# Two AdaLN-FFN layers on one core: x1b ahead of xq_lo, c_lo behind out_sum, the mixing products a step later, and a longer loop

## The chip, the core and the metric

The kernel runs on one core of a Trainium2 chip. The core has TensorE (PE, the matrix engine, with its weight loads as PEld), VectorE (DVE), ScalarE (ACT), GpSimd (POOL) and SyncE (SP), which issues DMAs. Each works through its own queue in order; semaphores tie the queues together. The metric is the time of one execution in microseconds, the median of several runs.

## What is computed

Two layers, each a residual with a feed-forward block, over x of shape (128, 32, 512), float32:

```
h   = gelu(gelu(cond @ W0 + b0) @ W1 + b1)
att = softmax(h @ W2 + b2)                        # 8 weights for each of 128 samples
y   = einsum('boi,bih->boh', att mixes 8 matrices of 32x32, x) + att @ bias_k
x   = x + y @ W_up.T + lora of the argmax expert of 4 (logits y @ gate_w.T + bias)

c   = conv1d(x, weight, 9 taps, 4 groups) + (cond @ c_weight.T)[:, :, None] + fside
x   = x + c @ W_base.T + b_base + lora of the top 2 of 8 experts, by softmax weight
```

## The kernel before

**Tiling.** The 128 samples of 32 rows are 32 tiles of 128 rows by 512 (NT = 32). Float32 products are made of a high and a low part: for an operand v, v_hi is a rounded copy that ScalarE makes, v_lo = v − v_hi comes from GpSimd or VectorE, and TensorE adds hi·hi, lo·hi and hi·lo. So y, xq and c each have a _hi and a _lo.

**Pipeline.** `body(i, par)` is one step, written for each engine. In step i the first layer of tile i is computed (up), the convolution and base matmuls of tile i−1, and the gate, delta and output of tile i−2. `iterate` writes out steps 0 to FIRST−1, loops over pairs of steps up to LAST, and writes out the rest up to step 33, where the pipeline drains. The order on each engine is that of the code; nothing is scheduled. The buffers y32, y_hi, y_lo, xq, xq_hi, xq_lo, x1p, prod, gsum, mix_w and the banks ps_turn, ps_ct, ps_conv exist once; x1b, xt and ot twice.

**One tile's way.** prod (GpSimd, `make_prod`, L332) weighs the 8 matrices; gsum (VectorE, `mix_sums`, L536, in two halves) sums them; mix_w (`mix_blocks`, L544, two halves) spreads them into a block matrix. TensorE's `mix` (L845) gives ps_mix, VectorE's `y_sum` (L554) y32, ScalarE y_hi (L437), GpSimd y_lo (L391; L359 for tile 0). TensorE multiplies with up_hi and up_lo in two halves (`up_half`, L804 for y_hi, L809 for y_lo). The half j = 1 also gives the gate's logits: VectorE's gl, max, max_index and zm (L702 to L714) pick the expert, `turn_z` (L825) turns zm on TensorE, `z_high` (L425) and `z_low` (L642) make zT, `lora_delta` (L833) adds it. `x1_sum` (L634) then makes x1p, from which two DMAs on SyncE and two on ScalarE's queue fill xq, and GpSimd makes x1b = x1p + b_base (L381). xq_hi is ScalarE's (L467), xq_lo GpSimd's (L376). The convolution is nine matmuls of 512 columns (L907): xq_hi by conv_hi (3), xq_hi by conv_lo (3), then, after a wait for xq_lo, xq_lo by conv_hi (3). `conv_out` (L432, four activations) makes c32, `turn_c` (L650) transposes it on VectorE, c_hi (L487) and c_lo (L737) split it. Base matmuls: L949 with c_hi, L954 with c_lo, for j = 0 and 1; the wait for c_lo stands ahead of L954 with j = 0. The second gate (L675 to L692) makes hw, `turn_hw` (L817) turns it into ps_turn, hT_hi (L471) and hT_lo (L627, `turned_low`) split it, six delta matmuls follow (L930), and `out_sum` (L660, two halves of 256 columns) adds x1b into ot, which SyncE stores.

**Head.** Before step 0 the weights are turned ("fills", L766): each is a set of transposes on TensorE, a high part on ScalarE (L420) and a low part on VectorE (L528). The fills of W_base stand in step 0 on TensorE and need four copies base_p by GpSimd, two at L356 and two at L363, from w_base in two loads; then a_p, g_p and b1m_t.

Of the kernel before, what the change touches and what calls it, by code (L numbers as in the profile page):

```python
# [39 lines left out]
def adaln_ffn(nc, x, cond, fside, W0, b0, W1, b1, W2, b2, wmix, bias_k, w_up, gate_w,  # L40
# [6 lines left out]
    with ExitStack() as ctx:  # L47
# [175 lines left out]
        FIRST, LAST = 4, NT - 4  # L223
# [89 lines left out]
        def _(pool):  # L313
# [46 lines left out]
            make_prod(2)  # L360
# [10 lines left out]
            def body(i, par):  # L371
                if once(i - 1):

                    pool.wait_ge(xqhi_done, i)
                    pool.wait_ge(xq_in, i * XQ)
                    pool.tensor_tensor(xq_lo[:], xq[:], xq_hi[:], ALU.subtract).then_inc(xqlo_done, 1)  # L376
                    if isinstance(i, int) and i == 1:
                        pool.wait_ge(in_rows, 32)
                    pool.wait_ge(x1_done, i)
                    after(pool, out_done, (i - 2) * 2)  # L380
                    pool.tensor_tensor(x1b[:, 1 - par].rearrange("p (m q) -> p m q", q=NQ),  # L381
                                       x1p[:].rearrange("p q m -> p m q"),
                                       bbase_s[:].rearrange("p (m q) -> p m q", q=NQ),
                                       ALU.add).then_inc(x1b_done, 1)
                if once(i + 3):
                    make_prod(i + 3)
                if once(i + 1):

                    pool.wait_ge(y32_done, i + 2)
                    pool.wait_ge(yhi_done, i + 2)  # L390
                    pool.tensor_tensor(y_lo[:], y32[:], y_hi[:], ALU.subtract).then_inc(ylo_done, 1)  # L391

# [3 lines left out]
        def _(act):  # L396
# [59 lines left out]
            def body(i, par):  # L456
# [11 lines left out]
                if once(i - 2):  # L468

                    act.wait_ge(ht_done, i - 1)  # L470
                    act.activation(hT_hi[:], ps_turn[:, 0, 0:P], ACT.Copy).then_inc(hthi_done, 1)  # L471
                if isinstance(i, int) and i == 0:
                    high_part(NF1)
                    high_part(NF1 + 1)
                if once(i):
                    z_high(i)
                if once(i - 1):
                    conv_out(i - 1)
# [26 lines left out]
        def _(dve):  # L505
# [24 lines left out]
            def mix_sums(t, half):  # L530

                if half == 0:
                    dve.wait_ge(prod_done, t + 1)
                    after(dve, mixw_done, t * 2)
                o2 = slice(half * C // 2, (half + 1) * C // 2)
                dve.tensor_reduce(gsum[:, o2], prod[:, o2], AX_X, ALU.add).then_inc(gsum_done, 1)  # L536
# [83 lines left out]
            mix_sums(1, 0)  # L620
            mix_sums(1, 1)
# [45 lines left out]
            def body(i, par):  # L667
                if once(i - 2):
# [4 lines left out]
                    if once(i + 1):  # L673
                        mix_blocks(i + 1, 0)
                    dve.max(m81[:], logits).then_inc(m81_ready, 1)  # L675
                    dve.wait_ge(m81_ready, t + 1)
                    if once(i + 1):
                        mix_blocks(i + 1, 1)
# [17 lines left out]
                elif once(i + 1):  # L696
                    mix_blocks(i + 1, 0)
                    mix_blocks(i + 1, 1)
                if once(i):
# [5 lines left out]
                    if once(i + 2):  # L705
                        mix_sums(i + 2, 0)
                    dve.max(m80[:], gl0[:]).then_inc(gate0_step, 1)
                    dve.wait_ge(gate0_step, i * G0 + 2)
                    if once(i + 2):
                        mix_sums(i + 2, 1)  # L710
# [13 lines left out]
                if once(i):  # L724
                    z_low(i)
                if final:
                    x1_sum(i, par)
                if once(i - 1):
                    turn_c(i - 1)
                if once(i - 2):  # L730
                    out_sum(i, par, 0)
                if once(i) and not final:
                    x1_sum(i, par)
                if once(i - 1):

                    dve.wait_ge(chi_done, i * 2)
                    dve.tensor_tensor(position_major(c_lo),  # L737
                                      ps_ct[:, 0].rearrange("m (b p o) -> m b p o", b=SPT, p=NQ),
                                      position_major(c_hi), ALU.subtract).then_inc(clo_done, 1)
                if once(i - 2):  # L740
                    out_sum(i, par, 1)
# [12 lines left out]
        def _(pe):  # L754
# [44 lines left out]
            def up_half(t, j, cols, done):  # L799
# [6 lines left out]
                if j == 1:  # L806
                    pe.wait_ge(ylo_done, t + 1)
                for k in range(KC):
                    mm = pe.matmul(into, y_lo[:, k], up_hi[:, k, cols], start=False,  # L809
                                   stop=(k == KC - 1), skip_group_check=True)  # L810
# [64 lines left out]
            def body(i, par):  # L875
# [19 lines left out]
                if once(i - 1):  # L895
# [3 lines left out]
                    for part, (rhs, weights) in enumerate(((xq_hi, (conv_hi, conv_lo)), (xq_lo, (conv_hi,)))):  # L899
                        if part == 1:  # L900
                            if final:
                                lora_delta(i)
                            pe.wait_ge(xqlo_done, i)
                        for w in weights:
# [6 lines left out]
                            if final and part == 0 and w is conv_hi:  # L911
                                turn_z(i)
                            elif once(i - 2) and part == 0 and w is conv_hi:
                                turn_hw(i - 2)
# [5 lines left out]
                elif once(i) and not final:  # L920
                    turn_z(i)
                    up_half(i, 0, slice(0, HALF), up_done)
# [60 lines left out]
```

## Time and profile before

| | us |
|---|---|
| median of 3 runs | 386.49 |
| lowest, highest | 385.4, 386.59 |
| the profiled execution, whole | 386.59 |
| its span, first to last instruction | 384.8 |
| TensorE busy in the span | 365.6 (95%) |
| VectorE, GpSimd, ScalarE busy | 250.5, 166.8, 136.4 |

A row of the timeline gives start and length of an instruction and, in brackets, how long its engine had been idle and which instruction ended that. A matmul's recorded length overlaps with the next one's, so on TensorE starts are compared, not lengths. The chain is the work that ended last, followed back from the last instruction; there each piece counts only what it adds.

### The profile page before, as it was taken

Reading aid. Unit: us, or ns where it says so; the run is one execution under the profiler, and the core shown is the slowest. Engines: PE = TensorE matmul, PEld = TensorE weight load, DVE = VectorE, ACT = ScalarE, POOL = GpSimd, SP = SyncE. Lnnn points to the kernel's source line nnn. Section 1 sums busy time; section 2 is a strip of 40 time slices with the busy share of each in tenths; the row PEclk is TensorE's granted clock in tenths of the full one; section 3 lists DMA queues with packets and bytes.
Section 4 is the critical chain, followed back from the end, with each engine's and each line's share of the span. In section 5 each row is a group of like instructions: output and inputs, shape, how many; then the busy total and the mean of one; then the engine's idle time right before and its main releaser. Section 6 shows DMA issues by size and latency. Waiting matters only on the chain.

```text
span 384.8 us, 8253 instructions
## 1 busy us (share of the span) xinstructions
PE 365.6 (95%) x2487; PEld 342.0 (89%) x2487; DVE 250.5 (65%) x869; ACT 136.4 (35%) x379; POOL 166.8 (43%) x152
## 2 busy tenths in 40 slices
PE   4968999999999999999999999999999999999975
PEld 2766999999999999999999999999999999989864
DVE  3678576766667667666666767666666767755553
ACT  4642333333333333333332333333333333323241
POOL 4474234445454334345454333345555434434420
PEclk9997999999999999999999999999999999999999
DMA  5713323123222222122232322112222322112111
GB/s 131 248 50 119 117 65 116 63 75 82 82 82 82 82 82 51 49 63 82 82 82 82 82 82 64 47 58 76 82 82 82 82 82 80 31 56 82 57 55 56
DMA packets 31406, 30.77 MB, mean 80 GB/s; under 512 B 4740, under 2 KB 21556, under 8 KB 31392
## 3 DMA queue, kind: packets, MB, share of 16 engines
q1 hardware_dynamic: 21968, 25.99, 22.0%
q10 hardware_dynamic: 9216, 4.20, 4.5%
q0 software_dynamic: 208, 0.41, 0.4%
q8 instruction: 7, 0.11, 0.1%
q14 instruction: 7, 0.06, 0.0%
HBM read 13.79 MB, written 8.40 MB: 58 GB/s over the span
## 4 chain that ended last, share of the span: by engine, by line
PE 87%; DVE 2%; ACT 2%; DMA 1%; POOL 1%; issue 0%; ACTq 0%; SPq 0%; DVEq 0%
PE ps_base L949 19%; PE ps_conv L907 18%; PE ps_up L804 16%; PE ps_base L954 9%; PE ps_up L809 8%; PE ps_mix L845 7%; PE ps_base L930 6%; PE ps_up L833 2%; DMA xq<-x1p 1%; PE ps_turn L817 1%; PE ps_turn L825 1%; DVE x1p L634 1%; POOL base_p L363 1%; DVE ps_ct L650 0%; DVE base_lo L528 0%
## 5 line engine op out<-in xcount | busy, mean ns | idle before, releaser
L391 POOL TENSOR_TENSOR y_lo<-y,y_hi 128x512 fp32r<-128x512 f32 x31 | 40.3, 1300 | 174.5 <-ACT y_hi L437 174.5
L949 PE MATMUL ps_base<-base_hi,c_hi 128*128 128x392 f32 (+1 forms) x256 | 77.7, 320 | 3.1 <-ACT c_hi L487 3.1
L949 PE MATMUL ps_base<-base_lo,c_hi 128*128 128x392 f32 (+1 forms) x256 | 75.0, 310 | 0.0
L804 PE MATMUL ps_up<-up_hi,y_hi 128*128 128x292 f32 (+1 forms) x256 | 70.2, 301 | 0.3 <-ACT y_hi L437 0.3
L804 PE MATMUL ps_up<-up_lo,y_hi 128*128 128x292 f32 (+1 forms) x256 | 67.1, 290 | 0.0
L949 PEld LDWEIGHTS ps_base<-base_hi,c_hi 128*128 128x128 f32 x256 | 48.5, 189 | 3.4 <-DVE ot L660 3.4
L804 PEld LDWEIGHTS ps_up<-up_hi,y_hi 128*128 128x128 f32 x256 | 48.6, 190 | 3.2 <-ACT y_hi L437 0.4
L376 POOL TENSOR_TENSOR xq_lo<-xq,xq_hi 128x520 fp32r<-128x520 f32 x32 | 41.8, 1306 | 19.9 <-ACT xq_hi L467 19.8
L437 ACT ACTIVATE y_hi<-y 128x512 fp32r<-128x512 f32 x32 | 20.2, 632 | 84.4 <-DVE y L554 84.4
L381 POOL TENSOR_TENSOR x1b<-x1p,bbase_s 128x512 f32<-128x512 f32 x32 | 49.8, 1557 | 0.0
L804 PEld LDWEIGHTS ps_up<-up_lo,y_hi 128*128 128x128 f32 x256 | 48.7, 190 | 0.0
L954 PE MATMUL ps_base<-base_hi,c_lo 128*128 128x392 f32 (+1 forms) x256 | 48.3, 310 | 0.0
L949 PEld LDWEIGHTS ps_base<-base_lo,c_hi 128*128 128x128 f32 x256 | 48.2, 188 | 0.0
L809 PE MATMUL ps_up<-up_hi,y_lo 128*128 128x292 f32 (+1 forms) x256 | 43.3, 292 | 0.1
L954 PEld LDWEIGHTS ps_base<-base_hi,c_lo 128*128 128x128 f32 x256 | 40.3, 188 | 0.0
L432 ACT ACTIVATE c<-ps_conv,biasT 128x128 f32<-128x128 f32 x128 | 36.3, 366 | 2.8 <-PE ps_conv L907 2.8
L809 PEld LDWEIGHTS ps_up<-up_hi,y_lo 128*128 128x128 f32 x256 | 36.5, 189 | 0.4 <-POOL y_lo L391 0.3
L650 DVE STREAM_TRANSPOSE ps_ct<-c 128x256 f32<-128x256 f32 x64 | 29.3, 460 | 10.9 <-ACT c L432 9.5
L634 DVE TENSOR_TENSOR x1p<-ps_up,xt 128x512 f32<-128x512 f32 x32 | 34.1, 1067 | 1.5 <-PE ps_up L833 1.5
L845 PE MATMUL ps_mix<-mix_w,xt 128*128 128x128 f32 x256 | 34.7, 279 | 0.0
L660 DVE TENSOR_TENSOR ot<-ps_base,x1b 128x256 f32<-128x256 f32 x64 | 26.7, 418 | 11.4 <-PE ps_base L930 11.4
L845 PEld LDWEIGHTS ps_mix<-mix_w,xt 128*128 128x128 f32 x256 | 32.1, 195 | 0.2 <-issue 0.2
(157 smaller groups left out, 598.1 us busy)
## 6 DMA issues: line engine op xcount, KB each, us to landing
xt<-in_x SPq DMA_DIRECT2D x32, 256.0 KB, 2.9
out_x<-ot SPq DMA_DIRECT2D x32, 256.0 KB, 2.9
xq<-x1p SPq DMA_DIRECT2D x64, 64.0 KB, 2.2
xq<-x1p ACTq DMA_DIRECT2D x64, 64.0 KB, 2.4
rows<-agg_rows SPq DMA_DIRECT2D x2, 597.0 KB, 4.3
wup_raw<-in_L_ffn_W_up SPq DMA_DIRECT2D x2, 512.0 KB, 5.7
wbase_raw<-in_L_ffn_W_base SPq DMA_DIRECT2D x2, 512.0 KB, 5.3
rows<-agg_rows SPq DMA_DIRECT2D x1, 598.0 KB, 5.4
```

The costliest lines, as they stand in the source:

```text
L376: pool.tensor_tensor(xq_lo[:], xq[:], xq_hi[:], ALU.subtract).then_inc(xqlo_done, 1)
L381: pool.tensor_tensor(x1b[:, 1 - par].rearrange("p (m q) -> p m q", q=NQ), x1p[:].rearrange("p q m -> p m q"), bbase_s[:].rearrange("p (m q ...
L391: pool.tensor_tensor(y_lo[:], y32[:], y_hi[:], ALU.subtract).then_inc(ylo_done, 1)
L432: act.activation(c32[:, b], ps_conv[:, 0, b * NM:(b + 1) * NM], ACT.Identity, bias=biasT[:, bass.ds(t * SPT + b, 1)]).then_inc(c32_done, 1)
L634: dve.tensor_tensor(x1p[:].rearrange("p (j q) m -> p j q m", j=2), ps_up[:, :, 0:HALF].rearrange("p j (q m) -> p j q m", q=2), xt[:, par]. ...
L650: dve.transpose(ps_ct[:, 0, half * HALF:(half + 1) * HALF], c32[:, half * (SPT // 2):(half + 1) * (SPT // 2)].rearrange("p b m -> p (b m)"))\
L804: pe.matmul(into, y_hi[:, k], w[:, k, cols], start=(k == 0 and w is up_hi), stop=False, skip_group_check=True)
L809: mm = pe.matmul(into, y_lo[:, k], up_hi[:, k, cols], start=False, stop=(k == KC - 1), skip_group_check=True)
L845: mm = pe.matmul(ps_mix[:, 0, k * P:(k + 1) * P], xt[:, par, k * P:(k + 1) * P], mix_w[:].rearrange("p b o -> p (b o)"), start=True, stop= ...
L907: mm = pe.matmul(ps_conv[:, 0], w[:, s:s + NQ].rearrange("p s o -> p (s o)"), rhs[:, :, 1 + d:1 + d + NM], start=(w is conv_hi and part == ...
L949: pe.matmul(ps_base[:, j, 0:width], c_hi[:, q], w[:, q, j, 0:width], start=(q == 0 and w is base_hi), stop=False, skip_group_check=True)
L954: mm = pe.matmul(ps_base[:, j, 0:width], c_lo[:, q], base_hi[:, q, j, 0:width], start=False, stop=(q == NQ - 1), skip_group_check=True)
```

## The change

- GpSimd: in a step the order was xq_lo of tile i−1, x1b of tile i−1, prod of tile i+3, y_lo of tile i+1. It is now xq_lo of i−1, prod of i+2, y_lo of i+1, x1b of tile i. make_prod(2) is gone from the head.
- VectorE: mix_sums(i+1) takes the place of mix_blocks(i+1) in the second gate, and mix_blocks(i+1) that of mix_sums(i+2) in the first gate. z_low stands behind turn_c (not in step 31), and c_lo behind the second out_sum.
- ScalarE: z_high stands behind conv_out (not in step 31).
- TensorE: turn_hw stands ahead of the xq_lo part, behind six convolution matmuls instead of three; turn_z stands inside `up_half` of j = 0, between the y_hi and the y_lo matmuls.
- LAST is NT − 2 instead of NT − 4.

```diff
@@ -220,7 +220,7 @@
-        FIRST, LAST = 4, NT - 4
+        FIRST, LAST = 4, NT - 2
         STEPS = NT + 2
@@ -357,7 +357,6 @@
             pool.tensor_tensor(y_lo[:], y32[:], y_hi[:], ALU.subtract).then_inc(ylo_done, 1)
-            make_prod(2)
             pool.wait_ge(in_base[1], 16)
@@ -374,21 +373,23 @@
                     pool.tensor_tensor(xq_lo[:], xq[:], xq_hi[:], ALU.subtract).then_inc(xqlo_done, 1)
-                    if isinstance(i, int) and i == 1:
-                        pool.wait_ge(in_rows, 32)
-                    pool.wait_ge(x1_done, i)
-                    after(pool, out_done, (i - 2) * 2)
-                    pool.tensor_tensor(x1b[:, 1 - par].rearrange("p (m q) -> p m q", q=NQ),
+                if once(i + 2):
+                    make_prod(i + 2)
+                if once(i + 1):
+
+                    pool.wait_ge(y32_done, i + 2)
+                    pool.wait_ge(yhi_done, i + 2)
+                    pool.tensor_tensor(y_lo[:], y32[:], y_hi[:], ALU.subtract).then_inc(ylo_done, 1)
+                if isinstance(i, int) and i == 0:
+                    pool.wait_ge(in_rows, 32)
+                if once(i):
+
+                    pool.wait_ge(x1_done, i + 1)
+                    after(pool, out_done, (i - 1) * 2)
+                    pool.tensor_tensor(x1b[:, par].rearrange("p (m q) -> p m q", q=NQ),
                                        x1p[:].rearrange("p q m -> p m q"),
...
                                        ALU.add).then_inc(x1b_done, 1)
-                if once(i + 3):
-                    make_prod(i + 3)
-                if once(i + 1):
-
-                    pool.wait_ge(y32_done, i + 2)
-                    pool.wait_ge(yhi_done, i + 2)
-                    pool.tensor_tensor(y_lo[:], y32[:], y_hi[:], ALU.subtract).then_inc(ylo_done, 1)
@@ -469,13 +470,16 @@
                     act.activation(hT_hi[:], ps_turn[:, 0, 0:P], ACT.Copy).then_inc(hthi_done, 1)
+                final = isinstance(i, int) and i == NT - 1
+                if final:
+                    z_high(i)
+                if once(i - 1):
+                    conv_out(i - 1)
                 if isinstance(i, int) and i == 0:
...
                     high_part(NF1 + 1)
-                if once(i):
+                if once(i) and not final:
                     z_high(i)
-                if once(i - 1):
-                    conv_out(i - 1)
                 if isinstance(i, int) and i == 0:
@@ -531,7 +535,6 @@
                     dve.wait_ge(prod_done, t + 1)
-                    after(dve, mixw_done, t * 2)
                 o2 = slice(half * C // 2, (half + 1) * C // 2)
@@ -617,8 +620,6 @@
                               conv_hi[:], ALU.subtract).then_inc(conv_ready, 1)
-            mix_sums(1, 0)
-            mix_sums(1, 1)
             dve.wait_ge(in_rows, 32)
@@ -671,11 +672,11 @@
                     if once(i + 1):
-                        mix_blocks(i + 1, 0)
+                        mix_sums(i + 1, 0)
                     dve.max(m81[:], logits).then_inc(m81_ready, 1)
...
                     if once(i + 1):
-                        mix_blocks(i + 1, 1)
+                        mix_sums(i + 1, 1)
                     dve.max_index(ix1[:], m81[:], logits).then_inc(gate1_step, 1)
@@ -694,20 +695,20 @@
                 elif once(i + 1):
-                    mix_blocks(i + 1, 0)
-                    mix_blocks(i + 1, 1)
+                    mix_sums(i + 1, 0)
+                    mix_sums(i + 1, 1)
                 if once(i):
...
                     dve.wait_ge(gate0_step, i * G0 + 1)
-                    if once(i + 2):
-                        mix_sums(i + 2, 0)
+                    if once(i + 1):
+                        mix_blocks(i + 1, 0)
                     dve.max(m80[:], gl0[:]).then_inc(gate0_step, 1)
                     dve.wait_ge(gate0_step, i * G0 + 2)
-                    if once(i + 2):
-                        mix_sums(i + 2, 1)
+                    if once(i + 1):
+                        mix_blocks(i + 1, 1)
                     dve.max_index(ix0[:], m80[:], gl0[:]).then_inc(gate0_step, 1)
@@ -721,24 +722,25 @@
                 final = isinstance(i, int) and i == NT - 1
-                if once(i):
+                if final:
                     z_low(i)
-                if final:
                     x1_sum(i, par)
...
                     turn_c(i - 1)
+                if once(i) and not final:
+                    z_low(i)
                 if once(i - 2):
...
                     x1_sum(i, par)
+                if once(i - 2):
+                    out_sum(i, par, 1)
                 if once(i - 1):
...
                                       position_major(c_hi), ALU.subtract).then_inc(clo_done, 1)
-                if once(i - 2):
-                    out_sum(i, par, 1)
                 if once(i + 1):
@@ -796,7 +798,7 @@
-            def up_half(t, j, cols, done):
+            def up_half(t, j, cols, done, between=None):
@@ -805,6 +807,8 @@
                     pe.wait_ge(ylo_done, t + 1)
+                if between is not None:
+                    between(t)
                 for k in range(KC):
@@ -898,6 +902,8 @@
                         if part == 1:
+                            if once(i - 2) and not final:
+                                turn_hw(i - 2)
                             if final:
@@ -910,16 +916,13 @@
                                 turn_z(i)
-                            elif once(i - 2) and part == 0 and w is conv_hi:
-                                turn_hw(i - 2)
                     mm.then_inc(conv_done, 1)
...
                 elif once(i) and not final:
-                    turn_z(i)
-                    up_half(i, 0, slice(0, HALF), up_done)
+                    up_half(i, 0, slice(0, HALF), up_done, turn_z)
                 if once(i - 2):
...
                     pe.wait_ge(hthi_done, i - 1)
```

GpSimd, one step of the loop, from one prod to the next, before (y_lo is the low part of y, xq_lo that of the convolution's input, x1b the first layer's result plus bias):

```order
L332 TENSOR_TENSOR prod<-wmix_t,att_b 128x256
L389 REGISTER_ALU
L391 TENSOR_TENSOR y_lo<-y,y_hi 128x512 [waits yhi_done,y32_done]
L374 REGISTER_ALU
L375 REGISTER_ALU [waits xqhi_done]
L376 TENSOR_TENSOR xq_lo<-xq,xq_hi 128x520 [waits xq_in]
L221 ISA [waits x1_done]
L381 TENSOR_TENSOR x1b<-x1p,bbase_s 128x512 [waits out_done]
L221 ISA
L332 ISA [waits gsum_done]
L332 TENSOR_TENSOR prod<-wmix_t,att_b 128x256
```

and after:

```order
L332 TENSOR_TENSOR prod<-wmix_t,att_b 128x256
L382 TENSOR_TENSOR y_lo<-y,y_hi 128x512 [waits yhi_done,y32_done]
L387 REGISTER_ALU
L221 ISA [waits x1_done]
L389 TENSOR_TENSOR x1b<-x1p,bbase_s 128x512 [waits out_done]
L374 REGISTER_ALU [waits xqhi_done]
L375 TENSOR_TENSOR xq_lo<-xq,xq_hi 128x520 [waits xq_in]
L221 ISA
L332 ISA [waits gsum_done]
L332 TENSOR_TENSOR prod<-wmix_t,att_b 128x256
```

x1b has moved from behind xq_lo to between y_lo and xq_lo.

VectorE, from the first out_sum (ot) to y at the end of a step, before:

```order
L660 TENSOR_TENSOR ot<-ps_base,x1b 128x256 [waits stored0]
L221 REGISTER_ALU [waits lb_done]
L634 TENSOR_TENSOR x1p<-ps_up,xt 128x512 [waits x1b_done,xq_in]
L736 REGISTER_ALU
L737 TENSOR_TENSOR c_lo<-ps_ct,c_hi 128x4x4x32 [waits chi_done]
L660 TENSOR_TENSOR ot<-ps_base,x1b 128x256
L554 ISA [waits ylo_done,mix_done]
L554 TENSOR_TENSOR y<-ps_mix,rows 128x512
```

and after:

```order
L661 TENSOR_TENSOR ot<-ps_base,x1b 128x256 [waits stored0]
L221 REGISTER_ALU [waits lb_done]
L635 TENSOR_TENSOR x1p<-ps_up,xt 128x512 [waits x1b_done,xq_in]
L661 TENSOR_TENSOR ot<-ps_base,x1b 128x256
L740 REGISTER_ALU
L741 TENSOR_TENSOR c_lo<-ps_ct,c_hi 128x4x4x32 [waits chi_done]
L557 ISA [waits ylo_done,mix_done]
L557 TENSOR_TENSOR y<-ps_mix,rows 128x512
```

c_lo has changed places with the second ot.

VectorE, first gate of the step, before (gl is the logits, m their maxima):

```order
L702 TENSOR_TENSOR gl<-ps_up,ebias_s 128x4 [waits upgate_done]
L704 ISA
L533 REGISTER_ALU [waits gate0_step]
L221 ISA [waits prod_done]
L536 TENSOR_REDUCE gsum<-prod 128x16 [waits mixw_done]
L707 MAX m<-gl 128x8
L708 REGISTER_ALU
L536 TENSOR_REDUCE gsum<-prod 128x16 [waits gate0_step]
```

and after:

```order
L703 TENSOR_TENSOR gl<-ps_up,ebias_s 128x4 [waits upgate_done]
L705 ISA
L544 ISA [waits gate0_step]
L547 TENSOR_TENSOR mix_w<-gsum,quad 128x64 [waits mix_done,gsum_done]
L708 MAX m<-gl 128x8
L709 REGISTER_ALU
L547 TENSOR_TENSOR mix_w<-gsum,quad 128x64 [waits gate0_step]
```

The two mix_w stand where the two gsum stood; the gsum now stand in the second gate.

## Rows read from the trace of the kernel before

**Rows 1.** Stretch view, 60 to 320 us: busy time of each engine, clock, DMA.
```profile
core 0: us, PE busy (x) PEld busy (x) DVE busy (x) ACT busy (x) POOL busy (x), PEclk, DMA share, GB/s
60.00:320.00 260.00, 260.00 (x1814) 246.82 (x1813) 174.87 (x627) 92.47 (x268) 116.58 (x98) 1.00 0.25 73
```

**Rows 2.** Timeline of a step in the loop: GpSimd, and TensorE's xq_lo part.
```profile
185.21 1.29 POOL L391 TENSOR_TENSOR y_lo<-y,y_hi 128x512 fp32r<-128x512 f32 x1 [5.69 <-ACT y_hi L437]
...
186.78 1.30 POOL L376 TENSOR_TENSOR xq_lo<-xq,xq_hi 128x520 fp32r<-128x520 f32 x1 [0.28 <-ACT xq_hi L467]
...
188.04 1.56 POOL L381 TENSOR_TENSOR x1b<-x1p,bbase_s 128x512 f32<-128x512 f32 x1
...
188.90 0.87 PE L907 MATMUL ps_conv<-xq_lo,conv_hi 128*128 128x512 f32 x3
...
189.56 0.74 POOL L332 TENSOR_TENSOR prod<-wmix_t,att_b 128x256 f32<-128x256 f32 x1
```

**Rows 3.** The same timeline, earlier: the previous xq_lo part, then VectorE and one weight load.
```profile
178.14 0.88 PE L907 MATMUL ps_conv<-xq_lo,conv_hi 128*128 128x512 f32 x3
...
181.40 0.42 DVE L660 TENSOR_TENSOR ot<-ps_base,x1b 128x256 f32<-128x256 f32 x1 [0.42 <-PE ps_base L930]
...
182.72 0.68 DVE L737 TENSOR_TENSOR c_lo<-ps_ct,c_hi 128x512 fp32r<-128x512 f32 x1
...
183.32 0.41 DVE L660 TENSOR_TENSOR ot<-ps_base,x1b 128x256 f32<-128x256 f32 x1
...
183.46 0.72 PEld L954 LDWEIGHTS ps_base<-base_hi,c_lo 128*128 128x128 f32 x4
...
183.65 0.68 DVE L554 TENSOR_TENSOR y<-ps_mix,rows 128x512 f32<-128x512 f32 x1
```

**Rows 4.** Chain that ended last, in order of time, 312 to 345 us: start, length.
```profile
317.40 0.11 PE ps_turn L817
...
319.05 0.94 PE ps_up L804 x8
...
334.01 4.43 DMA xq<-x1p
...
339.16 0.98 PE ps_conv L907 x3
```

**Rows 5.** Waits: who waited for whom, us in total, times, longest.
```profile
DVE ot L660 <- PE ps_base L930: 11.4, 30, 0.7
...
PE ps_conv L907 <- ACT xq_hi L467: 0.9, 1, 0.9
```

**Rows 6.** Timeline, step 1: mix_w beside x1b.
```profile
34.76 1.98 DVE L544 TENSOR_TENSOR mix_w<-gsum,quad 128x64 f32<-128x64 f32 x2
...
35.12 1.53 POOL L381 TENSOR_TENSOR x1b<-x1p,bbase_s 128x512 f32<-128x512 f32 x1
```

**Rows 7.** Line view of L544: duration in ns, least, median, most.
```profile
L544 DVE TENSOR_TENSOR mix_w<-gsum,quad x64: 224/225/1566, 13.5 to 347.6; 128x64 f32<-128x64 f32 x64
```

**Rows 8.** Timeline of the head, 22 to 26 us.
```profile
22.39 0.73 POOL L332 TENSOR_TENSOR prod<-wmix_t,att_b 128x256 f32<-128x256 f32 x1 [1.70 <-DVE gsum L536]
...
23.07 2.11 POOL L363 COPY base_p<-wbase_raw 128x512 f32<-128x512 f32 x2
...
25.23 0.98 PE L766 MATMUL ps_base<-ident,base_p 128*128 128x128 f32 x7 [2.27 <-POOL base_p L363]
```

**Rows 9.** DMA view, issues from 10 to 21 us: KB, us to landing.
```profile
wbase_raw<-in_L_ffn_W_base SPq DMA_DIRECT2D x1, 512.0 KB, 4.2
```

**Rows 10.** Timeline of step 31: xq_lo, and the part that reads it.
```profile
360.10 1.30 POOL L376 TENSOR_TENSOR xq_lo<-xq,xq_hi 128x520 fp32r<-128x520 f32 x1 [0.36 <-ACT xq_hi L467]
...
364.53 0.86 PE L907 MATMUL ps_conv<-xq_lo,conv_hi 128*128 128x512 f32 x3
```

**Rows 11.** Stretch view in the head; the columns are those of rows 1.
```profile
37.50:40.00 2.50, 2.50 (x10) 1.99 (x9) 0.69 (x5) 0.49 (x3) 0.73 (x1) 0.50 0.00 0
```

More of the change, by code:

```diff
@@ L376, in body @@
                     pool.tensor_tensor(xq_lo[:], xq[:], xq_hi[:], ALU.subtract).then_inc(xqlo_done, 1)
-                    if isinstance(i, int) and i == 1:
-                        pool.wait_ge(in_rows, 32)
-                    pool.wait_ge(x1_done, i)
-                    after(pool, out_done, (i - 2) * 2)
-                    pool.tensor_tensor(x1b[:, 1 - par].rearrange("p (m q) -> p m q", q=NQ),
-                                       x1p[:].rearrange("p q m -> p m q"),
-                                       bbase_s[:].rearrange("p (m q) -> p m q", q=NQ),
-                                       ALU.add).then_inc(x1b_done, 1)
-                if once(i + 3):
-                    make_prod(i + 3)
+                if once(i + 2):
+                    make_prod(i + 2)
                 if once(i + 1):
@@ L391, in body @@
                     pool.tensor_tensor(y_lo[:], y32[:], y_hi[:], ALU.subtract).then_inc(ylo_done, 1)
+                if isinstance(i, int) and i == 0:
[4 more added lines that the diff above has]
+                    pool.tensor_tensor(x1b[:, par].rearrange("p (m q) -> p m q", q=NQ),
+                                       x1p[:].rearrange("p q m -> p m q"),
+                                       bbase_s[:].rearrange("p (m q) -> p m q", q=NQ),
+                                       ALU.add).then_inc(x1b_done, 1)
             iterate(pool, body)
```

## The prediction

> **What bounds the kernel now.** First the stretch view over the loop, 60 to 320 us: TensorE is busy 260.00 of 260 us at clock 1.00, VectorE 174.87 and GpSimd 116.58 [rows 1]. Then the time from one step to the next: the xq_lo part of the convolution starts at 178.14 and again at 188.90, so a step is 10.76 us [rows 2, 3]. Nothing in the loop waits on TensorE. The loop gets shorter only by less work there, and longer wherever a hidden wait comes out. So the third view is the timeline of one step, read for slack: how long before TensorE wants it is each operand ready? Last come the head and the end of the loop, where TensorE does wait: 2.27 us for base_p [rows 8], 0.9 us once for xq_hi [rows 5].
>
> **TensorE's own work stays.** No matmul is added or removed. A turn costs 0.11 us wherever it stands [rows 4]. turn_hw behind six convolution matmuls instead of three puts those 0.11 us ahead of the xq_lo part.
>
> **GpSimd: x1b now stands before xq_lo.** This is the largest term. In the step shown y_lo starts at 185.21, xq_lo runs from 186.78 to 188.08, x1b starts at 188.04 and prod at 189.56; TensorE's xq_lo part starts at 188.90 [rows 2]. So xq_lo has 188.90 − 188.08 = 0.82 us in hand. In the new order x1b follows y_lo and xq_lo follows x1b. Start to start, from the same rows: y_lo 1.26 us (taken as xq_lo to x1b), x1b 189.56 − 188.04 = 1.52, and xq_lo lasts 1.30. It would end at 185.21 + 1.26 + 1.52 + 1.30 = 189.29, 1.21 us later than now. In hand are 0.82 + 0.11 = 0.93. TensorE waits 0.28 us at least.
> That this comes back in every step follows from the chain that leads to y_lo, for it hangs on the same convolution. Behind the xq_lo part at 178.14 TensorE does up matmuls and the delta; VectorE's first out_sum sits idle 0.42 us for that delta and starts at 181.40, and from there x1p, c_lo, the second out_sum and y stand back to back until 184.33; y_hi follows and y_lo starts at 185.21 [rows 2, 3]. The change alters the order of the four, not their sum. So y_lo starts 185.21 − 178.14 = 7.07 us behind the xq_lo part, and the ring closes: 7.07 + 1.26 + 1.52 + 1.30, and 0.05 us until TensorE starts (base_p's end at 25.18 to 25.23 [rows 8]), is 11.20 us. After a wait the first weight load is exposed: three convolution matmuls took 0.98 us after one, 0.87 without [rows 2, 4]. That gives 11.20 to 11.30. Against 10.76 a step loses 0.44 to 0.54 us; I take 0.47, nearer the low end, since only one of the three loads stands bare and part of its time runs beside the matmul before.
>
> **VectorE: c_lo now stands behind the second out_sum.** c_lo ends at 183.40, and TensorE loads it as weights at 183.46 [rows 3]. An out_sum ahead of it adds 183.65 − 183.32 = 0.33 us, so c_lo ends at 183.73 and TensorE waits 0.3 us, in every step. The two waits don't add: TensorE gets to the xq_lo part 0.3 us later and waits only the rest there. The period is the longer of 10.76 + 0.31 = 11.07 and 11.2. What turn_c gains by standing ahead of z_low, and conv_out ahead of z_high, goes nowhere, since out_sum waits for the delta. z_low then ends about when TensorE loads it; up to 0.1 us there is swallowed by the wait for c_lo.
>
> **VectorE: mix_blocks now lies under GpSimd's work.** The 64 of them have a median of 0.225 us and a longest of 1.566 [rows 7]; the pair at 34.76 took 1.98 us and ended at 36.74, 0.09 us behind the end of an x1b (36.65) that was no longer than others, 1.53 against 1.56 [rows 2, 6]. Until now they ran in the loop while GpSimd sat idle (5.69 us before y_lo [rows 2]). After the change they take mix_sums' place, at 187.95 + 0.31 = 188.26 with the wait for c_lo, and meet xq_lo (to 189.29) and prod (0.74 more). With 0.09 us each the second ends near 190.1, and zm and hT_lo, two instructions on, near 190.8. TensorE would load for turn_z near 190.85, because turn_z has also been moved, behind eight up matmuls (0.94 us [rows 4]). It just fits: nothing in the sum, but it is rival B.
> The Trainium skill, page "SBUF — State Buffer", section "Who interferes with whom", says that a VectorE instruction with two SBUF inputs and a GpSimd instruction that reads SBUF exclude each other, and whichever comes second waits for the first to end. The trace agrees with its number for VectorE's side, 1.566 us; no row shows GpSimd held up.
>
> **How many steps.** xq_lo stands behind y_lo and x1b in steps 2 to 30, that is 29. In step 31, the last with new input, xq_lo ended at 361.40 and was wanted at 364.53 [rows 10]: 3.13 us cover the 1.2. In the drain x1b(31) is done before xq's DMA has landed. 29 × 0.47 = 13.6 us.
>
> **Head.** make_prod(2) waits for mix_sums(1) and stands ahead of two copies of base_p. It started at 22.39 after 1.70 us idle, so y_lo(0) ended at 20.69; the copies ran from 23.07 to 25.18, and TensorE waited 2.27 us for them [rows 8]. Their load took 4.2 us [rows 9] and stands in SyncE's queue ahead of the load that tile 0's y waits for, so they can start at 20.7: 2.4 us sooner. TensorE cannot gain more than the 2.27 us that it waited; −2.3. The other end is 0, if VectorE's mix_blocks(1) under the copies, or its work on the fills, takes the place. I take the full gain, because the rest of the head hangs on x1_sum behind these fills. One thing is left out: from 37.5 to 40 us the granted clock is 0.50, 1.2 GHz [rows 11], so 2.5 us of matmuls cost twice their loop time there, and 35 to 37.5 likewise. With less idle time ahead this may vanish, or come elsewhere: ±2.5 us.
>
> **End of the loop.** Two more steps run in the loop. In the first step written out behind it xq's DMA took 4.43 us on the chain and TensorE waited 0.9 us [rows 4, 5]. If leaving the loop is what slows it, that now falls on tile 30, whose xq is wanted in step 31, with the slack of rows 10: −0.9, or 0.
>
> **Sum**, on the profiled execution, whose own time is 386.59 us (span 384.8): 386.59 + 13.6 − 2.3 − 0.9 = 397.0. The median of the three runs is 0.1 lower: 396.9.
>
> **Rivals.** (A) The c_lo wait alone counts, the ring through xq_lo being shorter than read. The two rings lie only 0.13 us apart, which speaks for it; the rows of GpSimd, tight to 0.05 us, against. 29 × 0.31 − 3.2 = +5.8: 392.3. (B) Port contention: mix_w holds xq_lo up by its own 0.23 us, or comes so late that turn_z waits as long. For it: my margin is 0.05 us; against it: x1b in rows 6. 29 × (0.47 + 0.23) − 3.2 = +17.1: 403.6. (C) The other sign: the ring has slack that I don't see, y starts sooner because turn_c does, and nothing waits in the loop. It decides once y_lo starts 0.5 us sooner. Then 386.5 − 3.2 = 383.3. Against it stand 30 waits of out_sum for the delta, 11.4 us [rows 5]. (D) The same by half, 0.1 us per step: +2.9 − 3.2, no change.
>
> **Numbers.** Forecast 0.62, A 0.13, B 0.15, C 0.05, D 0.05. The forecast's own bounds: 11.6 to 15.7 for the steps (0.40 to 0.54), 0 to −2.3 for the head, 0 to −0.9 for the loop's end, ±2.5 for the clock; taken together about 392 to 402. With A and B the range is 390.5 to 405. A measurement of this kernel can tell about 0.3% from no change. Slower 0.90, same 0.05, faster 0.05.
>
> **What would show it.** 11.2 us from one xq_lo part to the next; TensorE idle in each step for c_lo and for xq_lo, some 0.4 us together; xq_lo starting where x1b ends and not where xq_hi does; mix_w at 0.5 us and more; the wait for base_p near 0; no 0.9 us for xq_hi. It is wrong if the period stays 10.76, or if most of the loss stands before turn_z or lora_delta.

## The result, and the profile after

| | before | after |
|---|---|---|
| median, us | 386.37 | 403.88 |
| span of the profiled execution | 384.8 | 401.0 |
| ratio to before, 95% interval | | 1.0448 [1.0414, 1.0481] |
| starts of the xq_lo part (timeline): step 5, step 29 | 81.28, 340.79 | 79.36, 354.34 |
| one step, (second − first) / 24 | 10.81 | 11.46 |

The 386.37 is the kernel before run beside the changed one. The change makes the kernel 4.5% slower. The 10.81 of before holds the one long step at the loop's end (11.97 us, step 28 to 29); the others are 10.76, and the changed kernel has no long step in this stretch. The forecast was 396.9 in a range of 390.5 to 405: the direction and the two waits that it summed were right, the size per step was 0.47 us where 0.70 were lost.

The stretch view of the loop (columns as in [rows 1]) hides the loss: TensorE still looks busy, because the record of a matmul reaches over the start of the next one, and after a wait a matmul counts from its weight load (185.71 for both, below). Only PEld has fallen, from 246.82.

```profile
60.00:320.00 260.00, 259.58 (x1703) 233.42 (x1701) 193.76 (x590) 85.18 (x246) 108.93 (x92) 1.00 0.24 70
```

The list of waits (as [rows 5]) names three operands that are late for TensorE in the loop:

```profile
PEld ps_conv L913 <- POOL xq_lo L375: 11.0, 29, 0.5
...
PEld ps_base L957 <- DVE c_lo L741: 6.9, 26, 0.4
...
PEld ps_up L837 <- DVE zT L643: 4.9, 16, 1.3
```

The first two were forecast, the third wasn't. The end of one step and then a whole one in the timeline, against [rows 2, 3]:

```profile
174.93 1.07 DVE L635 TENSOR_TENSOR x1p<-ps_up,xt 128x512 f32<-128x512 f32 x1 [0.15 <-PE ps_up L837]
...
182.51 0.98 PE L913 MATMUL ps_conv<-xq_lo,conv_hi 128*128 128x512 f32 x3
...
184.36 0.98 DVE L651 STREAM_TRANSPOSE ps_ct<-c 128x256 f32<-128x256 f32 x2 [0.43 <-ACT c L433]
...
185.37 0.28 DVE L643 TENSOR_TENSOR zT<-ps_turn,zT 32x128 fp32r<-32x128 f32 x1
...
185.71 0.30 PEld L837 LDWEIGHTS ps_up<-lb_w,zT 96*128 96x128 f32 x2 [0.19 <-DVE zT L643]
185.71 0.51 PE L837 MATMUL ps_up<-lb_w,zT 96*128 96x256 f32 x2
...
185.99 0.42 DVE L661 TENSOR_TENSOR ot<-ps_base,x1b 128x256 f32<-128x256 f32 x1 [0.34 <-PE ps_base L933]
...
186.42 1.06 DVE L635 TENSOR_TENSOR x1p<-ps_up,xt 128x512 f32<-128x512 f32 x1
...
189.89 1.29 POOL L382 TENSOR_TENSOR y_lo<-y,y_hi 128x512 fp32r<-128x512 f32 x1 [6.74 <-ACT y_hi L438]
...
191.14 1.55 POOL L389 TENSOR_TENSOR x1b<-x1p,bbase_s 128x512 f32<-128x512 f32 x1
...
192.65 1.30 POOL L375 TENSOR_TENSOR xq_lo<-xq,xq_hi 128x520 fp32r<-128x520 f32 x1
192.86 1.17 DVE L547 TENSOR_TENSOR mix_w<-gsum,quad 128x64 f32<-128x64 f32 x1 [0.20 <-DVE gl L703]
...
194.01 0.98 PE L913 MATMUL ps_conv<-xq_lo,conv_hi 128*128 128x512 f32 x3
...
194.15 0.58 DVE L547 TENSOR_TENSOR mix_w<-gsum,quad 128x64 f32<-128x64 f32 x1
```

And three rows of the same stretch of the kernel before:

```profile
179.47 0.28 DVE L642 TENSOR_TENSOR zT<-ps_turn,zT 32x128 fp32r<-32x128 f32 x1 [0.88 <-ACT zT L425]
...
180.01 0.97 DVE L650 STREAM_TRANSPOSE ps_ct<-c 128x256 f32<-128x256 f32 x2 [0.26 <-ACT c L432]
...
181.74 1.06 DVE L634 TENSOR_TENSOR x1p<-ps_up,xt 128x512 f32<-128x512 f32 x1
```

GpSimd's half of the ring is as summed: 189.89 to 191.14 is 1.25 us, to 192.65 1.51, xq_lo 1.30, TensorE 0.06 later. The other half was 7.07 us and is 189.89 − 182.51 = 7.38. z_low stands behind turn_c and ends at 185.65; lora_delta starts at 185.71 and takes 0.51 us with its load exposed. x1_sum starts 3.91 us behind the xq_lo part, where it was 181.74 − 178.14 = 3.60. It does not wait for lora_delta in every step: in the one shown whole it follows the first out_sum at once, in the step before (174.93) it stands idle 0.15 us for lora_delta. Taken as the median of steps 9 to 26, x1_sum starts 3.85 us behind the xq_lo part, against 3.58 before and 3.67 with the z steps put back (q_u_z below). The difference to the last, 0.18 us, is what the z steps add.

Where the 16.2 us of span lie: the first xq_lo part starts at 34.41 instead of 37.78, −3.4. From there to that of step 31 (378.97 against 364.53), +17.8. From there to the end 22.0 instead of 20.3, +1.8. The forecast had −2.3, +12.7 (13.6 − 0.9) and 0. In the head the wait for base_p is gone, as forecast; the copies start where y_lo ends:

```profile
19.44 1.27 POOL L359 TENSOR_TENSOR y_lo<-y,y_hi 128x512 fp32r<-128x512 f32 x1 [2.06 <-ACT y_hi L438]
20.66 2.15 POOL L362 COPY base_p<-wbase_raw 128x512 f32<-128x512 f32 x2
...
22.87 1.09 PE L768 MATMUL ps_base<-ident,base_p 128*128 128x128 f32 x8
```

The low clock of [rows 11] has moved: it is 1.00 from 34 to 40 us and 0.62 in the drain. Stretch view, after:

```profile
34.00:40.00 6.00, 5.48 (x38) 5.02 (x37) 4.43 (x11) 1.98 (x7) 0.59 (x1) 1.00 0.00 0
```

```profile
390.50:395.00 4.50, 4.42 (x18) 4.45 (x19) 1.26 (x5) 0.45 (x2) 0.00 (x0) 0.62 0.15 58
```

At the loop's end ScalarE still waits 2.25 us for tile 30's xq, against 0.36 to 0.52 in the six steps before, but in step 31, where it is hidden: no wait of TensorE for xq_hi is left.

```profile
375.16 0.64 ACT L468 ACTIVATE xq_hi<-xq 128x520 fp32r<-128x520 f32 x1 [2.25 <-DMA xq<-x1p]
```

### The profile page after: what moved, and what is told of

It is laid out like the page before. It is cut to its first block, busy times and chain, and to the rows that moved or that the text cites. A ratio compares the mean times of both kernels' runs of the same rounds, so it can differ in the third digit from the quotient of the medians.

```text
span 401.0 us, 8304 instructions
## 1 busy us (share of the span) xinstructions
PE 382.8 (95%) x2487; PEld 343.2 (86%) x2487; DVE 286.1 (71%) x869; ACT 136.4 (34%) x379; POOL 165.2 (41%) x152
## 4 chain that ended last, share of the span: by engine, by line
PE 86%; DVE 3%; ACT 2%; issue 1%; ACTq 1%; POOL 0%; DVEq 0%; POOLq 0%
PE ps_conv L913 19%; PE ps_base L952 18%; PE ps_up L806 15%; PE ps_base L957 10%; PE ps_up L813 7%; PE ps_mix L849 6%; PE ps_base L933 5%; PE ps_up L837 3%; PE ps_turn L821 1%; PE ps_turn L829 1%; ACTq L499 1%; ACT c L433 1%; DVE x1p L635 1%; DVE ps_ct L651 0%; DVE mix_w L547 0%
## 5 line engine op out<-in xcount | busy, mean ns | idle before, releaser
L952 PE MATMUL ps_base<-base_lo,c_hi 128*128 128x392 f32 (+1 forms) x256 | 75.9, 313 | 0.0
L806 PE MATMUL ps_up<-up_hi,y_hi 128*128 128x292 f32 (+1 forms) x256 | 67.1, 290 | 0.3 <-ACT y_hi L438 0.3
L547 DVE TENSOR_TENSOR mix_w<-gsum,quad 128x64 f32<-128x64 f32 x64 | 54.4, 851 | 6.6 <-DVE gl L703 5.3
L957 PE MATMUL ps_base<-base_hi,c_lo 128*128 128x392 f32 (+1 forms) x256 | 51.7, 324 | 0.1
L813 PE MATMUL ps_up<-up_hi,y_lo 128*128 128x292 f32 (+1 forms) x256 | 45.4, 299 | 0.1
L957 PEld LDWEIGHTS ps_base<-base_hi,c_lo 128*128 128x128 f32 x256 | 39.0, 190 | 7.3 <-DVE c_lo L741 6.9
L472 ACT ACTIVATE hT_hi<-ps_turn 128x128 fp32r<-128x128 f32 x32 | 8.9, 278 | 82.6 <-PE ps_turn L821 82.6
L849 PE MATMUL ps_mix<-mix_w,xt 128*128 128x128 f32 x256 | 34.3, 277 | 0.0
```

What stands on the lines that cost most here:

```text
L547: dve.tensor_tensor(mix_w[:, b2], gsum[:].unsqueeze(1).to_broadcast([P, SPT // 2, C]), quad[:, b2].unsqueeze(2).to_broadcast([P, SPT // 2, ...
L806: pe.matmul(into, y_hi[:, k], w[:, k, cols], start=(k == 0 and w is up_hi), stop=False, skip_group_check=True)
L849: mm = pe.matmul(ps_mix[:, 0, k * P:(k + 1) * P], xt[:, par, k * P:(k + 1) * P], mix_w[:].rearrange("p b o -> p (b o)"), start=True, stop= ...
L952: pe.matmul(ps_base[:, j, 0:width], c_hi[:, q], w[:, q, j, 0:width], start=(q == 0 and w is base_hi), stop=False, skip_group_check=True)
L957: mm = pe.matmul(ps_base[:, j, 0:width], c_lo[:, q], base_hi[:, q, j, 0:width], start=False, stop=(q == NQ - 1), skip_group_check=True)
```

## The experiments

A step below is always (start of the xq_lo part in step 28 − that in step 5) / 23. The next step is left out because in before and in the three kernels built on it (b_p, b_c, b_z) it is the long one at the loop's end, 11.92 to 11.98 us. Before is 10.76 by this measure.

| kernel | median, us | ratio to before, 95% | step, us |
|---|---|---|---|
| changed | 403.88 | 1.045 [1.041, 1.048] | 11.46 |
| u_z: z steps put back | 419.59 | 1.089 [1.081, 1.096] | 12.04 |
| u_p: x1b put back | 400.76 | 1.039 [1.036, 1.042] | 11.43 |
| u_cz: c_lo and z put back | 407.99 | 1.058 [1.055, 1.062] | 11.66 |
| u_pcz: x1b, c_lo, z put back | 411.78 | 1.069 [1.067, 1.072] | 11.70 |
| q_all: changed, quad in PSUM | 401.22 | 1.040 [1.036, 1.044] | 11.45 |
| q_u_z | 397.30 | 1.029 [1.025, 1.033] | 11.27 |
| q_u_cz | 397.16 | 1.029 [1.025, 1.033] | 11.27 |
| q_u_pcz | 388.03 | 1.006 [1.004, 1.008] | 10.97 |
| q_u_pczh: turn_hw put back too | 381.90 | 0.991 [0.988, 0.995] | 10.75 |
| b_p: before, x1b moved alone | 398.45 | 1.032 [1.029, 1.036] | 11.27 |
| b_c: before, c_lo moved alone | 391.43 | 1.014 [1.011, 1.017] | 10.99 |
| b_z: before, z steps moved alone | 391.93 | 1.015 [1.012, 1.019] | 10.98 |

### Taking parts out of the changed kernel

**u_z.** The z steps of the diff reversed:

```diff
-                    up_half(i, 0, slice(0, HALF), up_done, turn_z)
+                    turn_z(i)
+                    up_half(i, 0, slice(0, HALF), up_done)
```

with z_high ahead of conv_out and z_low ahead of turn_c as before.

> The changed kernel with only the z steps put back (turn_z ahead of the up matmuls, z_high ahead of conv_out, z_low ahead of turn_c). Theory T: in the changed kernel z_low ends 3.1 us behind the xq_lo part, lora_delta waits about 0.25 us for it and x1_sum starts 0.3 us later, which lengthens the ring through y_lo, x1b and xq_lo from 11.20 to 11.46 us. Putting it back gives 11.20 us a step, 29 x 0.25 = 7 us less than 403.9: about 396.6, and no wait of ps_up L837 for zT. Rival R (port contention): the loss beyond my sum comes from mix_w beside GpSimd's work, which stays; 403.9 then, within 1 us.

Measured: 419.6, 16 us slower instead of 7 faster. Both theories missed. The timeline shows what neither had:

```profile
201.54 1.30 POOL L375 TENSOR_TENSOR xq_lo<-xq,xq_hi 128x520 fp32r<-128x520 f32 x1
201.75 1.17 DVE L544 TENSOR_TENSOR mix_w<-gsum,quad 128x64 f32<-128x64 f32 x1 [0.20 <-DVE gl L700]
...
202.80 0.73 POOL L332 TENSOR_TENSOR prod<-wmix_t,att_b 128x256 f32<-128x256 f32 x1
...
203.03 0.58 DVE L544 TENSOR_TENSOR mix_w<-gsum,quad 128x64 f32<-128x64 f32 x1
...
203.79 0.32 DVE L712 SCALAR_TENSOR_TENSOR zm<-iota_e,ix,ps_up 128x96 f32<-128x96 f32 x1
...
204.03 0.28 DVE L625 TENSOR_TENSOR hT_lo<-ps_turn,hT_hi 128x128 fp32r<-128x128 f32 x1
...
204.41 0.29 PE L825 MATMUL ps_turn<-ident,zm 128*96 128x128 f32 x1 [0.55 <-DVE zm L712]
```

The first mix_w ends 0.08 us behind xq_lo, the second 0.08 behind prod. zm is late, and so is hT_lo right behind it on VectorE; TensorE's turn_z, now early again, waits for both. The list of waits names zm, but zm was done at 204.11, and turn_z follows the end of hT_lo (204.31), which must have read ps_turn first. Moving turn_z behind the up matmuls was the cover for moving mix_blocks.

**u_p.** x1b(i−1) back behind xq_lo(i−1), the block of the diff reversed:

```diff
                     pool.tensor_tensor(xq_lo[:], xq[:], xq_hi[:], ALU.subtract).then_inc(xqlo_done, 1)
...
+                    pool.wait_ge(x1_done, i)
+                    after(pool, out_done, (i - 2) * 2)
+                    pool.tensor_tensor(x1b[:, 1 - par].rearrange("p (m q) -> p m q", q=NQ),
...
-                    pool.wait_ge(x1_done, i + 1)
-                    after(pool, out_done, (i - 1) * 2)
-                    pool.tensor_tensor(x1b[:, par].rearrange("p (m q) -> p m q", q=NQ),
```

> The changed kernel with only x1b put back behind xq_lo. Theory T: a second ring, through lora_delta's wait, x1_sum, the second out_sum and c_lo, is nearly as long as the one through x1b (c_lo ends 5.9 us behind the xq_lo part where TensorE wanted it at 5.3), about 11.4 us a step; so only 0 to 3 us are gained: 401 to 404. Rival R2 (x1b ahead of xq_lo is the whole loss): 10.76 us a step and about 384.

400.8, and a step of 11.43. R2 misses by 17 us. The time is just under T's range and the step near T's, but not by T's ring: TensorE rarely waits for zT (4 times), and most for zm at turn_z, a wait that the changed kernel does not have, and for c_lo.

```profile
PEld ps_turn L827 <- DVE zm L713: 9.3, 25, 0.5
PEld ps_base L955 <- DVE c_lo L739: 8.9, 26, 0.4
```

With x1b back behind xq_lo the first mix_w of a step lies beside x1b and takes 1.59 us (204.48 to 206.07), longer than the 1.17 beside xq_lo. So u_p trades one wait for another and does not price x1b; a version of it with the contention taken out, as below, was not run.

**u_cz** and **u_pcz.** c_lo ahead of out_sum(·, 1) again, and in u_pcz x1b too as in u_p, both with the z steps back:

```diff
                     x1_sum(i, par)
-                if once(i - 2):
-                    out_sum(i, par, 1)
                 if once(i - 1):
...
                                       position_major(c_hi), ALU.subtract).then_inc(clo_done, 1)
+                if once(i - 2):
+                    out_sum(i, par, 1)
```

> The changed kernel with c_lo back ahead of the second out_sum and the z steps put back; x1b stays ahead of xq_lo. Theory T: the ring through x1b alone, 11.20 us a step, as summed in the prediction: 396 to 397, the same as with the z steps alone put back within 1 us. Rival (the c_lo wait adds to the xq_lo wait): 9 us less than that run.

> The changed kernel with x1b, c_lo and the z steps all put back; what stays is the mixing a step later, no prod in the head, turn_hw behind six matmuls and the longer loop. Theory T: 10.76 us a step, TensorE never idle in the loop, mix_w still long (0.5 to 1.2 us) but harmless; head and loop end gain 3.2 us against the kernel before: 383 to 384. Rival R (port contention costs time): 0.2 us or more per step, 389 or more.

408.0 and 411.8: both miss for u_z's reason. In u_pcz, where nothing else is late, TensorE's loads wait 34.3 us in 30 places for zm by the list (hT_lo behind it ends last); the second mix_w meets x1b and takes 1.39 us.

```profile
PEld ps_turn L823 <- DVE zm L710: 34.3, 30, 1.5
```

```profile
208.72 0.23 DVE L542 TENSOR_TENSOR mix_w<-gsum,quad 128x64 f32<-128x64 f32 x1 [0.21 <-DVE gl L698]
208.81 1.55 POOL L380 TENSOR_TENSOR x1b<-x1p,bbase_s 128x512 f32<-128x512 f32 x1
...
209.06 1.39 DVE L542 TENSOR_TENSOR mix_w<-gsum,quad 128x64 f32<-128x64 f32 x1
```

### Taking the contention out

mix_w = gsum × quad has both operands in SBUF. quad is a constant mask of 4 columns, so it can lie in unused columns of a PSUM bank. It is copied there once, in step 1, and mix_w waits once for that; nothing else changes.

```diff
+                    if isinstance(i, int) and i == 1:
+                        dve.tensor_copy(ps_up[:, 1, H - SPT:H], quad[:]).then_inc(slots_ready, 1)
...
-                                  quad[:, b2].unsqueeze(2).to_broadcast([P, SPT // 2, C]), ALU.mult)\
+                                  (quad if isinstance(t, int) and t < 3 else ps_up[:, 1, H - SPT:H])[:, b2].unsqueeze(2).to_broadcast([P, SPT // 2, C]), ALU.mult)\
```

**q_all**, the changed kernel so:

> The changed kernel, with the constant mask quad read from PSUM by mix_w for tiles 3 on, so that mix_w has one SBUF operand. Port theory: mix_w beside GpSimd falls from 0.58 and 1.16 us to about 0.25, as nothing is left to wait for. Theory T2: port contention costs time only by making zm late for turn_z, and in the changed kernel turn_z stands late enough; so the time stays within 1 us of the changed kernel's (ratio 1.045). Rival B of the prediction (contention is in the loss itself): 6 us less.

Rows of the line view in q_all:

```profile
L549 DVE TENSOR_TENSOR mix_w<-gsum,ps_up 128x64 f32<-128x64 f32 x58 | 12.8, 221 | 7.1 <-DVE gl L707 6.0
L549 DVE TENSOR_TENSOR mix_w<-gsum,quad 128x64 f32<-128x64 f32 x6 | 3.6, 622 | 0.2
```

The 58 with quad in PSUM take 221 ns in the same place; in the changed kernel the mean of 64 was 851. The step is 11.45 against 11.46, so in the changed kernel contention costs nothing in the loop, and rival B falls. The time is 2.7 us lower, 1.7 more than T2's margin, with intervals that overlap. The two profiled executions, 401.0 and 399.3 us of span, differ by 1.7 us, and 1.5 of these lie in the drain, where q_all's matmuls ran at a granted clock of 1.00 and the changed kernel's at 0.50 from 391 to 394 us: 399.3 − 378.81 = 20.5 us from step 31's xq_lo part to the end, against 22.0.

**q_u_z** and **q_u_cz**, u_z and u_cz with quad in PSUM:

> The same with the z steps put back. With quad in SBUF that was 419.6 us, turn_z waiting for zm. T2: without contention zm is in time, and what remains is the ring through x1b of 11.20 us a step that the prediction summed: 396 to 397 (ratio 1.027), no wait at turn_z. Rival (the late zm has another cause than the port): above 410.

> c_lo and the z steps put back, quad in PSUM: only x1b ahead of xq_lo is left of the reorderings that were to cost time. The prediction's ring: 11.20 us a step, 29 x 0.44 - 2.5 = +10 us, 396 (ratio 1.027), the same as with c_lo moved too within 1 us, since the two waits are not to add. Rival (they add): 9 us less than q_u_z.

397.3 and 397.2, both 11.27 us a step: the ring through x1b as the prediction summed it (11.20 to 11.30), and c_lo's wait not added to it. The late zm and hT_lo were contention, 22 us in u_z: with mix_w at 221 ns the wait for zm is gone. T2 had no wait at turn_z at all; q_u_z still has one for ps_turn, 5.4 us in 29 places, which costs nothing there (turn_z starts 0.82 us behind the xq_lo part, as in b_p at 0.81).

**q_u_pcz:**

> x1b, c_lo and the z steps put back, quad in PSUM. With quad in SBUF that was 411.8 us. T2: 10.76 us a step and the gains of the head and the loop's end, 2 to 3 us below the kernel before: 382.5 to 384 (ratio 0.993). Rival: the mixing steps cost something beside the port (the gates' chains got longer), 390 or more.

388.0, 10.97 us a step, between T2's 384 and the rival's 390. The one wait left in the loop is at turn_z, and it isn't zm:

```profile
209.52 0.27 PE L819 MATMUL ps_turn<-ident,hw 128*128 128x128 f32 x1
209.55 0.95 PE L911 MATMUL ps_conv<-xq_lo,conv_hi 128*128 128x512 f32 x3
209.83 0.28 ACT L470 ACTIVATE hT_hi<-ps_turn 128x128 fp32r<-128x128 f32 x1 [2.34 <-PE ps_turn L819]
210.14 0.29 DVE L625 TENSOR_TENSOR hT_lo<-ps_turn,hT_hi 128x128 fp32r<-128x128 f32 x1 [0.39 <-ACT hT_hi L470]
...
210.53 0.29 PE L827 MATMUL ps_turn<-ident,zm 128*96 128x128 f32 x1
```

ps_turn exists once: turn_z may write it only when hT_lo has read it (210.43), and turn_hw, three convolution matmuls later than before, makes hT_lo late. So I put turn_hw back as well.

**q_u_pczh:**

```diff
-                            if once(i - 2) and not final:
-                                turn_hw(i - 2)
...
+                            elif once(i - 2) and part == 0 and w is conv_hi:
+                                turn_hw(i - 2)
```

> x1b, c_lo, the z steps and turn_hw all put back, quad in PSUM: what stays of the change is the mixing a step later, no prod in the head, and the longer loop. In the run without turn_hw put back a step was 10.97 us, with turn_z held up 0.2 us by hT_lo, which follows turn_hw. T2: 10.76 us a step, 29 x 0.21 = 6 us less than 388.0: 382 to 383, ratio 0.99 and below 1. Rival (the 0.2 us come from the PSUM operand or the longer gate chain): 10.97 again, 388.

381.9, ratio 0.991 with an interval below 1, at 10.75 us a step: a version that beats both kernels, the one before by 0.9%. It keeps the mixing a step later, the head without prod, the longer loop, and quad in PSUM. The gain lies outside the loop's steps: its first xq_lo part starts at 34.47 us against 37.78 (without the low clock that before has there), and the long step at the loop's end is gone (11.97 − 10.76 = 1.2 us).

### One part alone on the kernel before

b_p is u_p's diff the other way round, on the kernel before; b_c is u_cz's, the c_lo lines alone. b_z moves the z steps on all three engines:

```diff
-                if once(i):
+                if once(i) and not final:
                     z_high(i)
-                if once(i - 1):
-                    conv_out(i - 1)
...
                     turn_c(i - 1)
+                if once(i) and not final:
+                    z_low(i)
...
-                    turn_z(i)
-                    up_half(i, 0, slice(0, HALF), up_done)
+                    up_half(i, 0, slice(0, HALF), up_done, turn_z)
```

> The kernel before with x1b alone moved ahead of xq_lo (no other step moved). The prediction's ring: xq_lo 1.21 us later against 0.82 us in hand, 11.20 to 11.27 us a step, +13 to +15 us: 399 to 401. Nothing else in the loop waits. Rival (the ring needs the other moves to close): under 390.

> The kernel before with c_lo alone moved behind the second out_sum. The prediction: 0.31 us a step, 11.07 us, +9 us: 395. Rival (c_lo only 0.2 us late, as the changed kernel's chain shows for it): 392.

> The kernel before with the z steps alone moved (turn_z inside the up matmuls, z_high behind conv_out, z_low behind turn_c). The prediction counted this as nothing, at most 0.1 us that another wait swallows. Theory T2: z_low ends 0.25 us after TensorE would load zT, and x1_sum starts 0.3 us later, so 0.25 to 0.3 us a step, 11.0 to 11.05 us: 393 to 395. If the prediction's reading held: 386.

b_p: 398.5, 11.27 us a step, 0.51 longer than before: the ring closes by itself, with no other move. The time is just under the 399 to 401 expected. b_c: 391.4, 10.99, at its rival's time and not my 395; the step is 0.23 longer, not 0.31. c_lo is loaded 0.30 us later than before (5.63 against 5.33 us behind the xq_lo part, median of steps 9 to 26), and part of that was hidden. b_z: 391.9, 10.98: these steps cost 0.22 us, a little under T2's 0.25 to 0.3, and so is the time. Zero, as the prediction had it, is excluded. In b_z TensorE itself loses the time: lora_delta starts 0.11 us later (3.06 against 2.95 us behind the xq_lo part, same medians) and takes 0.50 instead of 0.40 us. In each, TensorE waits longest in the loop for the operand that was moved; from the lists of waits of b_p, b_c and b_z:

```profile
PEld ps_conv L910 <- POOL xq_lo L376: 19.0, 28, 0.9
```

```profile
PEld ps_base L954 <- DVE c_lo L739: 7.8, 29, 0.3
```

```profile
PEld ps_up L839 <- DVE zT L645: 4.6, 15, 1.1
```

## Why the prediction was right, and where not

**The loop has nothing to gain:** held. Only q_u_pczh gets back to 10.75, none below.

**x1b ahead of xq_lo, 0.44 to 0.54 us a step:** held, and is the best supported step: 0.51 alone (b_p) and 0.51 in q_u_cz, both 11.27. Within these bounds I took 0.47, 0.04 too little.

**c_lo behind the second out_sum, 0.31, not adding to it:** held in kind; 0.23 alone (b_c), and q_u_z equals q_u_cz.

**The z steps, "goes nowhere" and "up to 0.1 us, absorbed":** this step failed. They cost 0.22 alone (b_z) and 0.18 on top of the ring (11.45 − 11.27). turn_c gained nothing in the changed kernel by standing ahead of z_low: it starts 1.85 us behind the xq_lo part (184.36 − 182.51), before 180.01 − 178.14 = 1.87. z_low, set behind its 0.98 us, came at 2.86 us instead of 1.33. I compared the end of z_low with the load of lora_delta, saw 0.1 us, and let the wait for c_lo swallow it. It could not: the delay goes on into x1_sum, which is on the very ring that I had summed, while the wait for c_lo adds nothing to that ring. The 0.18, with the 0.04 of x1b, is the 0.23 us a step by which 0.47 was short of 0.70.

**The sum.** Between the profiled executions the forecast was 5.9 us short (397.0 against 402.86): 5.1 of them in the steps (12.7 against 17.8), 1.8 in the drain, less 1.1 in the head. The medians, 396.9 and 403.88, lie 7.0 apart. The 403.88 is above the forecast's own bounds, 392 to 402; it is inside 390.5 to 405 because room was made there for rival B, whose mechanism fell, and that part is luck. The 402 was also added too low: with the upper bounds of the steps and the clock and no gain in the head or at the loop's end it is 386.5 + 15.7 + 2.5 = 404.7.

**turn_hw, 0.11 us:** too small in general. With an early turn_z it costs 0.2 us a step by way of ps_turn (q_u_pcz against q_u_pczh, 6.1 us). In the changed kernel turn_z is late (1.76 us behind the xq_lo part) and no wait for ps_turn is on its list; turn_hw was not put back there alone.

**Port contention, "it just fits":** held for the changed kernel (q_all), by the cover named, the up matmuls ahead of turn_z. What I hadn't seen is how much hung on that cover: without it 22 us (u_z against q_u_z). The Trainium skill, page "SBUF — State Buffer", section "Who interferes with whom", has a VectorE instruction with two SBUF inputs contend with a GpSimd instruction that reads SBUF, and one with at most one SBUF input, outside the modes that use both ports, not. The runs agree on both: 1.16 us with two, 0.221 with one. That whichever comes second waits, as the prediction has it from there, showed for VectorE only. xq_lo took 1.30 beside mix_w and 1.30 without; in u_pcz x1b started at 208.81, 0.09 us behind a mix_w that lasted until 208.95, and took 1.55 us as everywhere else.

**Head, −2.3:** right in kind, the 2.27 us wait is gone. The first xq_lo part came 3.4 us sooner, and two things share that. b_p still waits 2.3 us for base_p but has no low clock in its head, and stands at 36.98 against 37.78 before. q_u_z, with the prod moved out of the head as in the changed kernel, has no such wait, but a clock of 0.50 from 34 to 40 us, and stands at 37.65. So part of the 3.4 us is the execution that was profiled, and not the change. In the drain the low clock cost 1.5 us instead (q_all). The ±2.5 covered both.

**Loop's end, −0.9:** held, 1.2 by the long step that is gone; the slow DMA moved to tile 30 and is hidden.

**Rivals.** The time landed next to rival B's 403.6, but not by its mechanism (q_all). A falls, since x1b alone gives 11.27; C and D fall, since a step is 11.46.

What stays open: whether x1b, c_lo and the z steps could be kept in another order at no cost, what c_lo and the z steps cost together without x1b and without contention, and why xq's DMA is slow in the first written-out step; none was tried.

## What to carry to other kernels

When the bounding engine never waits, list for every moved instruction how long before its use the operand is ready, and follow each delay round the whole ring, not only to its first reader; a delay of 0.2 us that returns in each of 29 steps outweighs a gain of 3 us in the head. Moves can cover one another: undoing one part of a change may cost more than the change, so test parts both out of the new kernel and alone in the old one. A VectorE instruction with two SBUF operands should not lie beside GpSimd's long ones when something waits for it; a small constant operand moved to PSUM took that wait away.

## What the runs showed of the hardware

mix_w on 128x64 elements took 0.22 us alone, 1.16 beside xq_lo and 0.58 beside prod, each time ending 0.08 to 0.09 us behind GpSimd's instruction, and 0.221 us beside them with one operand in PSUM. GpSimd's instructions were not longer for it, not even one that started 0.09 us behind a mix_w. TensorE's granted clock fell to 0.50, 1.2 GHz, for a few us at different places in kernels with the same matmuls: from 34 to 40 us before and in q_u_z, from 391 to 394 us in the changed kernel, and in q_all not before 397 us, where no matmul was left. The time of one kernel goes with it: the four of q_u_z took 395.9 us at a mean granted clock of 1.000, 396.9 at 0.996, 397.7 at 0.995 and 399.9 at 0.987. A difference of 1 to 2 us between two single executions of these kernels says nothing about the change.
